# Reordering the issue lists of a fused cross-attention and two-expert FFN kernel

## The edit

Only calls change places in the engines' lists; the zero products go from 159 to 157 and are spread differently. SyncE issues the reload of slots 1 and 2 ahead of the weights of slot 1, the reloads of 3 and 4 ahead of the weights of 3, and the reload of 5 ahead of the weights of 5. TensorE makes the first product of slot 1 ahead of the second product of slot 0, and the transposes of slots 1 and 2 ahead of both. GpSimd normalises slot 2 two scatters sooner. ScalarE and VectorE have their attention and routing steps, and the splitting of the weights, in another order; ScalarE's `keep_hi(0, 0)` goes ahead of `set_y(0)`. The diff cut to its core:

```diff
 # SyncE
             reload(0)
             choose_weights(0)
             choose(1)
-            choose_weights(1)
             reload(1)
             choose(2)
             reload(2)
+            choose_weights(1)
             choose_weights(2)
             choose(3)
-            choose_weights(3)
             reload(3)
             choose(4)
             reload(4)
+            choose_weights(3)
             choose_weights(4)
             choose(5)
+            reload(5)
             choose_weights(5)
-            reload(5)
...
 # GpSimd
             scatter(8)
             scatter(9)
+            second_norm(2)
             scatter(10)
             scatter(11)
-            second_norm(2)
             second_scale(ATT[4])
...
 # ScalarE
             bend(0, 0)
+            add_up(ATT[3])
+            bend(0, 1)
             keep_probs_t(ATT[4])
-            add_up(ATT[3])
+            keep_x2t(1)
+            keep_hi(0, 0)
+            keep_hi(0, 1)
+            keep_x2t(2)
             set_y(0)
-            keep_hi(0, 0)
-            bend(0, 1)
-            keep_x2t(1)
-            keep_hi(0, 1)
             bend(1, 0)
             add_square(12)
-            keep_x2t(2)
...
 # VectorE
-            wo_low(1)
+            set_scale(ATT[4])
             set_place(ATT[3])
-            set_scale(ATT[4])
             wo_low(0)
+            second_norm(1)
             merge(0, 0)
-            second_norm(1)
+            merge(0, 1)
+            x2t_low(1)
             hidden_low(0, 0)
...
 # TensorE
-            keep_warm(11)
+            keep_warm(5)
             first_product(0, 0)
+            keep_warm(5)
             pe.wait_ge(x2t_lo_done, 1)
             rank(ATT[3])
             first_product(0, 1)
             turn_probs(ATT[4])
-            readout(ATT[4])
-            keep_warm(20)
-            end_warm()
+            keep_warm(9)
             pe.wait_ge(total_done, 4)
             turn_x2n(1)
-            second_product(0, 0)
-            first_product(1, 0)
+            readout(ATT[4])
             pe.wait_ge(x2t_lo_done, 2)
             turn_x2n(2)
+            end_warm()
+            first_product(1, 0)
+            second_product(0, 0)
             first_product(1, 1)
             second_product(0, 1)
```

More of the change, by code:

```diff
@@ L476, in _ @@
             scatter(0)
+            second_scale(ATT[1])
             scatter(1)
             first_scale(ATT[3])
-            second_scale(ATT[1])
             scatter(2)
@@ L502, in _ @@
             send(0, 1)
+            send(1, 0)
             second_norm(5)
-            send(1, 0)
+            send(1, 1)
             second_norm(6)
-            send(1, 1)
             send(2, 0)
@@ L509, in _ @@
             send(3, 0)
+            send(3, 1)
             second_norm(7)
-            send(3, 1)
             send(4, 0)
@@ L640, in _ @@
             centre(7)
-            keep_xc_t(2)
             exps(2)
             exps(3)
+            keep_xc_t(2)
+            add_square(0)
+            keep_probs_t(ATT[1])
+            add_square(1)
             keep_xc_t(3)
[L645 to L648, removed]
+            wi_hi(0)
             add_up(ATT[0])
+            add_square(2)
+            add_square(3)
             exps(4)
@@ L656, in _ @@
             keep_probs_t(ATT[2])
-            add_square(2)
-            add_square(3)
-            keep_xc_t(4)
             centre(10)
             centre(11)
+            keep_xc_t(4)
+            wi_hi(1)
             add_up(ATT[1])
-            wi_hi(0)
+            wo_hi(1)
             keep_xc_t(5)
@@ L676, in _ @@
             centre(14)
-            centre(15)
             keep_probs_t(ATT[3])
             biases()
+            centre(15)
             add_up(ATT[2])
@@ L682, in _ @@
             keep_xc_t(7)
-            wo_hi(1)
+            add_square(8)
             keep_x2t(0)
-            add_square(8)
             add_square(9)
@@ L713, in _ @@
             keep_x2t(3)
+            keep_hi(2, 0)
             set_y(2)
-            keep_hi(2, 0)
             bend(2, 1)
@@ L720, in _ @@
             keep_x2t(4)
+            bend(3, 1)
             set_y(3)
-            bend(3, 1)
             keep_hi(3, 1)
             bend(4, 0)
+            keep_x2t(5)
+            set_y(4)
             keep_hi(4, 0)
-            keep_x2t(5)
             bend(4, 1)
-            set_y(4)
-            keep_x2t(6)
             keep_hi(4, 1)
+            set_y(5)
             bend(5, 0)
             keep_hi(5, 0)
-            set_y(5)
+            keep_x2t(6)
             bend(5, 1)
             keep_hi(5, 1)
+            keep_x2t(7)
             bend(6, 0)
+            set_y(6)
             keep_hi(6, 0)
-            keep_x2t(7)
             bend(6, 1)
-            set_y(6)
             keep_hi(6, 1)
@@ L748, in _ @@
             keep_hi(8, 0)
-            set_y(8)
             bend(8, 1)
             keep_hi(8, 1)
+            set_y(8)
         @block.vector
@@ L920, in _ @@
             first_stats(1)
+            set_penalty()
             set_gate()
@@ L923, in _ @@
             first_stats(3)
-            set_penalty()
             score_max(ATT[0])
@@ L929, in _ @@
             first_stats(6)
+            set_scale(ATT[0])
             first_stats(7)
-            set_scale(ATT[0])
             score_max(ATT[1])
@@ L935, in _ @@
             add_readout(1)
-            set_scale(ATT[1])
             second_mean(ATT[0])
             gate(0)
+            set_scale(ATT[1])
             gate(1)
             flag(ATT[0])
[L941 to L944, removed]
             add_readout(2)
             add_readout(3)
+            set_place(ATT[0])
+            second_mean(ATT[1])
+            gate(2)
+            score_max(ATT[2])
+            set_shift(ATT[2])
+            gate(3)
+            first_stats(8)
+            flag(ATT[1])
             first_stats(9)
-            second_mean(ATT[1])
             first_stats(10)
-            gate(2)
-            gate(3)
+            first_stats(11)
             set_scale(ATT[2])
-            first_stats(11)
-            flag(ATT[1])
+            wi_low(0)
+            set_place(ATT[1])
             add_readout(4)
-            set_place(ATT[1])
             add_readout(5)
@@ L960, in _ @@
             second_mean(ATT[2])
+            first_stats(12)
             gate(4)
             gate(5)
-            first_stats(12)
             first_stats(13)
             score_max(ATT[3])
-            first_stats(14)
             set_shift(ATT[3])
@@ L970, in _ @@
             flag(ATT[2])
+            first_stats(14)
+            set_place(ATT[2])
             first_stats(15)
-            set_place(ATT[2])
             wi_low(1)
             set_scale(ATT[3])
-            wi_low(0)
+            second_norm(0)
             add_readout(8)
             add_readout(9)
-            second_norm(0)
             add_readout(10)
@@ L981, in _ @@
             second_mean(ATT[3])
+            wo_low(1)
             gate(8)
@@ L984, in _ @@
             score_max(ATT[4])
+            set_shift(ATT[4])
             gate(9)
-            set_shift(ATT[4])
             gate(10)
@@ L998, in _ @@
             add_readout(13)
-            x2t_low(1)
-            merge(0, 1)
             add_readout(14)
             add_readout(15)
+            hidden_low(0, 1)
             second_mean(ATT[4])
-            hidden_low(0, 1)
+            x2t_low(2)
+            merge(1, 0)
             gate(12)
-            merge(1, 0)
             gate(13)
-            x2t_low(2)
+            gate(14)
             hidden_low(1, 0)
-            gate(14)
             gate(15)
@@ L1027, in _ @@
             hidden_low(3, 1)
+            add_base(2)
             merge(4, 0)
-            add_base(2)
             x2t_low(5)
@@ L1032, in _ @@
             merge(4, 1)
-            compare_sides()
             add_base(3)
@@ L1036, in _ @@
             merge(5, 0)
+            hidden_low(5, 0)
             x2t_low(6)
-            hidden_low(5, 0)
             merge(5, 1)
+            hidden_low(5, 1)
             add_base(4)
-            hidden_low(5, 1)
             merge(6, 0)
+            x2t_low(7)
             hidden_low(6, 0)
-            x2t_low(7)
             merge(6, 1)
@@ L1047, in _ @@
             merge(7, 0)
+            add_base(5)
             hidden_low(7, 0)
-            add_base(5)
             merge(7, 1)
@@ L1053, in _ @@
             merge(8, 0)
+            compare_sides()
             hidden_low(8, 0)
@@ L1223, in _ @@
             turn_xc(1)
-            keep_warm(11)
+            spread_gate()
+            keep_warm(5)
             turn_probs(ATT[0])
@@ L1227, in _ @@
             scores(ATT[1])
+            readout(ATT[0])
             pe.wait_ge(xc_t_done, 2)
             turn_xc(2)
-            readout(ATT[0])
+            keep_warm(5)
+            turn_probs(ATT[1])
             pe.wait_ge(xc_t_done, 3)
             turn_xc(3)
-            turn_probs(ATT[1])
-            spread_gate()
-            scores(ATT[2])
+            readout(ATT[1])
```

(20 more changed lines are left out.)

## The computation

```python
x = x + xattn(_layernorm(x), ctx_2048, mask)      # softmax(q ctx^T / 16) ctx, masked
n = _layernorm(x)
top = argmax(softmax(n @ Wg.T))                   # 0 or 1, per token
h0 = gelu(n @ W0a.T + b0a);  out0 = h0 @ W0b.T + b0b
h1 = relu(n @ W1a.T + b1a);  out1 = h1 @ W1b.T + b1b
x = x + where(top == 0, out0, out1)
```

## Where the time went without the edit

| what | value |
|---|---|
| median of three runs | 104.43 us |
| profiled execution, its time | 103.85 us |
| profiled execution, its span | 102.1 us |
| TensorE (PE) busy | 87.7 us, 86% |
| VectorE (DVE) busy | 72.8 us, 71% |
| ScalarE (ACT) busy | 67.7 us, 66% |
| GpSimd (POOL) busy | 53.6 us, 52% |
| `keep_warm` products, within PE's busy time | 13.2 us, 159 of them |
| weight copy into `wi_sel`, 512 KB, issue to landing | 4.0 us |
| mean granted TensorE clock | 0.978 |

### One profiled run, no edit

How to read it: one execution, slowest core, us unless ns; L and a number is a source line. 1 busy time by engine, 2 the same in 40 slices (tenths; PEclk the granted TensorE clock), 3 DMA queues, 4 the chain that set the end, 5 groups by cost and what they waited for, 6 DMA issues and landing times.

```text
span 102.1 us, 2752 instructions
## 1 busy us (share of the span) xinstructions
PE 87.7 (86%) x890; PEld 77.5 (76%) x890; DVE 72.8 (71%) x228; ACT 67.7 (66%) x183; POOL 53.6 (52%) x75
## 2 busy tenths in 40 slices
PE   3968899787979995959899999979999999999900
PEld 3957567556455893748898999969999999999800
DVE  5546569999996998369998677575597665775610
ACT  2556998999995999184976856455656485574200
POOL 3943405677667745780046788149786700076260
PEclk9999999999975999999999999999999999999997
DMA  2999999999236995993895839999496770012111
GB/s 53 282 357 362 416 388 411 390 373 384 102 109 252 370 392 193 291 410 120 337 314 223 335 119 369 314 289 403 152 342 263 282 305 0 6 51 103 51 51 51
DMA packets 12593, 25.58 MB, mean 250 GB/s; under 512 B 1698, under 2 KB 6946, under 8 KB 12324
## 3 DMA queue, kind: packets, MB, share of 16 engines
q1 hardware_dynamic: 10994, 21.18, 56.9%
q0 software_dynamic: 1536, 4.23, 11.5%
q10 hardware_dynamic: 50, 0.00, 0.0%
HBM read 10.53 MB, written 4.23 MB: 144 GB/s over the span
## 4 chain that ended last, share of the span: by engine, by line
PE 37%; ACT 25%; issue 13%; POOL 10%; DMA 4%; DVE 4%; POOLq 1%; SPq 1%; ACTq 0%; DVEq 0%
ACT square L556 6%; ACT probs L543 6%; PE ps_y L1204 5%; PE ps_y L1206 5%; PE ps_y L1212 5%; PE ps_hid L1175 5%; PE ps_hid L1181 5%; PE ps_hid L1177 5%; DMA x_sb<-x 4%; POOL routed L439 4%; ACT xc L527 4%; PE ps_read L1135 3%; POOL out L454 3%; POOL wi L448 3%; ACT xc_t L534 2%
## 5 line engine op out<-in xcount | busy, mean ns | idle before, releaser
L454 POOL DMA_INDIRECT out<-wo,slot_rows x16 | 15.6, 974 | 15.0 <-DVE wo L874 9.9
L439 POOL DMA_INDIRECT routed<-rows,place x16 | 16.9, 1059 | 7.4 <-issue 5.9
L856 DVE SCALAR_TENSOR_TENSOR ps_hid<-ps_hid,bias_sel,xc 128x256 f32<-128x256 f32 (+1 forms) x36 | 15.3, 472 | 5.7 <-ACT xc L585 5.6
L1175 PE MATMUL ps_hid<-x2t_hi,wi_sel 128*128 128x256 f32 (+1 forms) x72 | 18.2, 287 | 0.6 <-issue 0.6
L585 ACT ACTIVATE xc<-ps_hid,bias_sel 128x256 f32<-128x256 f32 (+1 forms) x36 | 14.7, 460 | 4.5 <-PE ps_hid L1181 4.4
L1177 PE MATMUL ps_hid<-x2t_hi,wi_sel 128*128 128x256 f32 (+1 forms) x72 | 17.6, 280 | 0.0
L1204 PE MATMUL ps_y<-wo_all,hid_hi 128*128 x64 | 16.2, 286 | 1.4 <-ACT hid_hi L594 1.2
L594 ACT CAST hid_hi<-ps_hid 128x512 fp32r<-128x512 f32 x16 | 9.4, 587 | 10.9 <-DVE ps_hid L856 9.8
L1206 PE MATMUL ps_y<-wo_all,hid_hi 128*128 x64 | 15.8, 281 | 0.0
L867 DVE TENSOR_TENSOR hid_lo<-ps_hid,hid_hi 128x512 fp32r<-128x512 f32 x16 | 11.0, 689 | 6.2 <-ACT hid_hi L594 6.0
L1067 PE MATMUL ps_y<-zeros 128*128 128x128 bf16 x159 | 13.2, 243 | 1.7 <-POOL ident L460 1.7
(11 more groups left out here) (98 smaller groups left out, 169.4 us busy)
## 6 DMA issues: line engine op xcount, KB each, us to landing
wi_sel<-wi_all SPq DMA_DIRECT2D x18, 512.0 KB, 4.0
x_sb<-x SPq DMA_DIRECT2D x8, 256.0 KB, 6.6
ctx_t_sb<-ctx_t SPq DMA_DIRECT2D x8, 256.0 KB, 7.0
ctx_sb<-ctx SPq DMA_DIRECT2D x8, 256.0 KB, 7.7
slot_rows<-routed SPq DMA_DIRECT2D x7, 260.0 KB, 3.7
bias_sel<-act_bias SPq DMA_DIRECT2D x9, 132.0 KB, 3.4
wi<-w_in SPq DMA_DIRECT2D x1, 1024.0 KB, 7.2
wo<-w_out SPq DMA_DIRECT2D x1, 1024.0 KB, 10.9
```

Source lines behind the costliest of these rows:

```text
L439: pool.indirect_dma_start(routed, bass.IndirectOffsetOnAxis(ap=place[:, t:t + 1], axis=0), rows[:, t], None).then_inc(scattered[A.a], 16)
L454: pool.indirect_dma_start(out, bass.IndirectOffsetOnAxis(ap=ids, axis=0), out_sb[:, s % 2, t], None).then_inc(stored[s % 2], 16)
L856: last = dve.scalar_tensor_tensor(out=hid_ps(u, q)[:, c], in0=hid_ps(u, q)[:, c], scalar=bias_sel[:, u % WI_BUFS, k:k + 1], in1=curve[:, q ...
L1175: pe.matmul(dst(c), weight(0, k, c), hi, start=(c == 0 and k == 0), stop=False, skip_group_check=True)
```

## On the chip

The edit cost 2.1% of the run time.

The changed kernel takes 106.36 us (median of 26 runs, 104.47 to 108.65) beside 104.5 us for the kernel before (26 runs, 102.33 to 108.09). The ratio is 1.0209, 95% interval [1.0144, 1.0274]: slower, by 1.4 to 2.7%. Every ratio here leaves out the slow runs, those more than 1.5% above the fastest of their kernel, so it is not the quotient of the medians, which would be 1.018. The single runs of one kernel differ by up to 5.6%, so the interval counts, not one run. The profiled executions took 106.3 us after (span 104.6 us) and 103.85 us before (span 102.1 us).

The account below looks back on a forecast made before the run. ScalarE and VectorE were taken to bound the kernel to about 30 us, TensorE the expert part; cutting TensorE's waits by 0.5 + 0.6 + 0.4 = 1.5 us made 102.9 us, range 101.0 to 104.8 us.

Parts of the forecast that it names:

- Another order can't shorten the first 30 us much: Up to about 30 us: ScalarE and VectorE are full (9.97 and 9.58 of 10 us), so reordering can't shorten it much.
- About 1.0 us is won ahead of and at the start of the dense stretch: TensorE's waits: 0.4 of 1.2 us goes before slot 0's second product, 0.6 us before slot 1's second-half first product.
- slot 1's late weights hold the stretch: Slot 1's weights, issued about 40.4 us, land near 44.5 us and hold its first product, so only 0.4 us is won.
- The 0.5 us of waiting for slot 5 goes: TensorE's 0.5 us wait before a late slot's transpose, taken as slot 5, goes with its reload ahead of the weight copy.
- The way to the other side that I named: Slots 1 and 2's weights land late, TensorE waits some 1.5 us: about 105.4 us; chance of over 2% slower 0.10.
- What I named as a bonus: If slot 1's weight copy slowed the scatter ahead of the reloads, the second part starts sooner: more than 1.5 us off.

## Review

### Why the prediction was wrong

The forecast was 102.9 us, 101.0 to 104.8 us; the kernel takes 106.36 us, ratio 1.0209 [1.0144, 1.0274]. The main cause is one move in SyncE's list: slot 1's weight copies were put behind the reloads of slots 1 and 2, so that the copies for two slots, 2.0 MB, go out back to back just as GpSimd issues the scatters of tiles 8 to 11. The scatters land late, and everything that waits for them is late: first the reload of slot 3, then its normalisation, then the scatters behind that. With slot 1's weights alone put back ahead of the reload, the kernel took 104.68 us, ratio 1.0054 [0.999, 1.0119]; with slot 3's weights put back as well, 104.24 us, ratio 1.0012 [0.9949, 1.0075]. TensorE's clock is not the cause: both profiles have a granted clock of 0.50 from 30 to 32 us and 1.00 from 34 us on, and the mean over all executions was 0.986 in the changed kernel, 0.974 to 0.983 in the kernel before and 0.984 in the changed kernel with SyncE's list of before. With slot 1's weights alone put back it was 0.992, so a little of that one gain may be clock.

Point by point:

- **Another order can't shorten the first 30 us much.** This held. TensorE began its first product of slot 1 at 44.74 us, where before its dense stretch had begun at 44.73 us with the second product of slot 0.
- **About 1.0 us is won ahead of and at the start of the dense stretch** (0.4 us ahead of slot 0's second product and 0.6 us by slot 2's early transposes). The size was right: the same second product of slot 1 came 1.05 us sooner. The reason given for why it isn't more, that slot 1's late weights hold the stretch, didn't show: TensorE waited 0.52 us and 0.63 us for VectorE there, on the normalised rows of slot 1 and the low part of its transpose, and for no weight copy. The gain was then lost in a new wait of 1.02 us for slot 3's normalised rows.
- **The 0.5 us of waiting for slot 5 goes, since its reload no longer stands behind a weight copy.** This is the step that failed. In the kernel before the weight copy was not the last thing that the reload waited for: once it was issued, SyncE waited 1.0 us more for the last scatter. So the copy's place could win little. The reload now stands ahead, but it is still issued when its last scatter has landed, and that scatter shared the DMA engines with the copies for slots 3 and 4, now also back to back. Slot 5's reload came 6.0 us after the scatter's issue instead of 4.4 us, at 65.73 us instead of 63.96 us, and TensorE's wait grew to 1.43 us. With those copies cut to an eighth of their bytes and no order changed, the reload came 3.9 us after the scatter; the time was 105.22 us, ratio 1.0182 [1.0092, 1.0272], which doesn't show a gain by itself.
- **The same step, for slot 3, was not priced at all.** I counted only when the moved copies would land for their own use, and not what they would run beside. Before, slot 3's reload was held in SyncE's queue until 50.13 us by a copy that waited for its buffer. The change took that hold away, and still the reload came at 51.70 us, as the scatter it needs had not landed: it was issued 1.56 us later than before and took 5.8 us instead of 4.9 us to land. The rows were normalised from 54.53 us on, against 54.44 us before, where they had come just in time; the gain ahead of them needed them 1 us sooner. With slot 1's weights put back the reload came at 49.85 us, 4.7 us after the scatter's issue instead of 6.4 us.
- **The way to the other side that I named did not happen.** In the changed kernel's profile TensorE never waited for the late weights of slots 1 and 2. The time came out slower in another way: through the scatters.
- **What I named as a bonus, that slot 1's copy slows the scatter ahead of the first reloads, isn't shown.** The first reload behind that group came 4.3 us after its last scatter's issue in the changed kernel and 6.05 us in the kernel before, but with slot 1's copies put back it was 4.35 us.

How the loss adds up in the two profiles: TensorE is level with the kernel before at 55.2 us, 1.05 us behind at slot 5's transposes (69.36 us against 68.31 us), and 1.9 us behind in the first half of slot 5's second product (82.73 us against 80.83 us), after a wait of 0.46 us for slot 7 and transposes of it that took 0.87 us instead of 0.60 us. Near the end it waits 0.68 us for ScalarE, which now sets slot 8's output bias last in its list, a move that the forecast put at nothing; its last matmuls start 2.56 us later (99.30 us against 96.74 us). The spans differ by 2.5 us.

SyncE's list of before, put into the changed kernel, gave 104.01 us; SyncE's new list, put into the kernel before, gave 109.08 us. So GpSimd's new order, which stores slot 1 before it waits for slot 6, is worth having beside SyncE's new list: without it the kernel took 111.29 us (108.36 us at the least), a part of which is a granted clock that fell to 0.50. With the weights of slots 1 and 3 put back, the remaining changes only equal the kernel before. In the profile of that kernel TensorE is 1.4 us ahead at slot 5's transposes (66.89 us against 68.31 us). Of this 0.5 us goes in a wait for slot 7, 0.86 us is left at the last matmuls of slot 7's second product (93.94 us against 94.80 us), and behind the wait of 0.68 us for ScalarE TensorE is level at the start of slot 8's (95.25 us against 95.27 us).

The Trainium skill says under "Issuing engines are not separate DMA queues" (DMA: Bandwidth & Descriptors) that transfers from sync and gpsimd run on the same 16 DMA engines and interleave. The traces agree: with the share of the engines at 1.02 up to 48 us, the reload that waits for the scatters of another queue came 6.4 us after the last of them was issued, and 4.7 us with the share at 0.67 and 0.21. In "Queues, rings and completion order" the same page says that a completion's semaphore write lands only after every earlier write from that DMA engine, across its queues. By that rule a scatter could be reported late behind full weight copies though its own bytes are through. That isn't what made it late here: in the changed kernel packets of the scatters' own queue still moved between 48.6 and 50.6 us, none moved after that, and the scatter landed at 51.1 us.

### What to carry to other kernels

Putting a small urgent transfer ahead of a large one in an issue list also moves the large one, and it must be asked what the large one will now run beside; here it was the scatters that the next urgent transfer waits for. A queue entry that holds the queue for a free buffer may at the same time space the traffic out, and taking the hold away pays nothing where the next wait ends just as late. When lists of several engines change together, undo one engine's list at a time, in both directions: the parts can be worth several us each with opposite signs.

### What the runs showed of the hardware

- A scatter of one tile's rows by GpSimd takes 0.96 us to issue (1.1 to 1.8 us for the first of a group), but the reload that waits for the last one of a group came 3.5 to 4.7 us later where no two slots' copies ran back to back beside it, and 5.0 to 8.1 us later where they did.
- The delay outlasts the bulk of the traffic. In the changed kernel the DMA engines moved 103 GB/s from 48 to 50 us and 6 GB/s from 50 to 52 us, while SyncE was still waiting for the scatter up to about 51 us. With slot 1's copies put back they moved 71 and then 4 GB/s from 46 to 50 us, and SyncE waited until about 49 us. The last packets, up to 50.6 us in the changed kernel, took 8.8% of the 16 engines' time from 48.6 us on, about one and a half engines' worth. So an almost quiet DMA does not say that a scatter is done.
- Waits of TensorE did not always cost clock. With SyncE's new list and GpSimd's list of before, the granted clock was 0.50 (1.2 GHz) from 48 to 50 us behind a wait of 2.57 us, and from 82 to 84 us behind one of 3.61 us; with SyncE's new list alone it stayed at 1.00 behind a wait of 2.92 us.
